# A compressed-interaction tower: block sums in one addition, one short-tile product per super, all layer-1 products split, four banks for D tiles

**Trace summary.** One profiled execution on the slowest core, in us unless ns is written; L12 is line 12 of the kernel. 1 busy time (PEld: TensorE's weight loads), 2 busy tenths in 40 slices (PEclk: granted clock), 3 DMA queues, 4 the chain that ended last, 5 costly groups with the idle time before them and its releaser, 6 DMA issues.

```text
span 882.3 us, 14394 instructions
## 1 busy us (share of the span) xinstructions
PE 850.2 (96%) x3550; PEld 662.3 (75%) x3550; DVE 803.3 (91%) x2648; ACT 681.3 (77%) x2277; POOL 714.3 (81%) x646
## 2 busy tenths in 40 slices
PE   2698999999999999999999999999999999999997
PEld 2376777777777777777777777777777777777775
DVE  3389999999999999999999999999999999999965
ACT  3476788887878888778888877888888787888861
POOL 6387888888888888889888888888888888777751
PEclk8899999999999999999999999999999999999999
DMA  5890624408071441808044170805317080530000
GB/s 185 182 177 3 154 11 94 71 18 148 3 157 8 95 69 29 136 4 158 7 107 58 39 125 4 161 4 118 46 40 124 4 161 3 128 33 1 1 0 1
DMA packets 87830, 63.30 MB, mean 72 GB/s; under 512 B 72385, under 2 KB 78657, under 8 KB 85826
## 3 DMA queue, kind: packets, MB, share of 16 engines
q1 hardware_dynamic: 81410, 56.74, 34.7%
q0 software_dynamic: 4096, 2.11, 1.5%
q10 hardware_dynamic: 2240, 3.54, 1.2%
HBM read 59.00 MB, written 3.36 MB: 71 GB/s over the span
## 4 chain that ended last, share of the span: by engine, by line
PE 93%; DVE 2%; DMA 2%; SPq 1%; POOL 1%; issue 1%; ACT 0%; DVEq 0%
PE P L788 27%; PE P L792 26%; PE P L791 26%; PE acc L773 6%; PE acc L782 2%; PE acc L781 2%; PE acc L783 2%; DVE acc L669 1%; PE acc L768 1%; POOL gathered L392 1%; DMA R<-x_dram 1%; SPq L334 1%; PE acc L841 1%; PE x_ps L841 0%; DMA x_dram<-x 0%
## 5 line engine op out<-in xcount | busy, mean ns | idle before, releaser
L500 ACT ACTIVATE t<-P,xT 128x128 f32<-128x128 f32 x2048 | 582.3, 375 | 116.6 <-PE P L792 109.8
L402 POOL TENSOR_TENSOR t<-t 128x512 f32<-128x512 f32 x384 | 497.1, 1295 | 116.6 <-ACT t L500 103.8
L669 DVE SCALAR_TENSOR_TENSOR acc<-P,xT,acc 128x128 f32<-128x128 f32 x1664 | 471.9, 342 | 36.1 <-PE P L792 35.6
L788 PE MATMUL P<-w_hi,u_hi 128*128 128x512 f32 x1024 | 434.1, 424 | 9.2 <-ACT t L500 3.8
L792 PE MATMUL P<-w_hi,u_lo 128*128 128x512 f32 x1024 | 401.4, 392 | 0.0
L791 PE MATMUL P<-w_lo,u_hi 128*128 128x512 f32 x1024 | 400.5, 391 | 0.0
L788 PEld LDWEIGHTS P<-w_hi,u_hi 128*128 128x128 f32 x1024 | 192.8, 188 | 77.2 <-DVE s_parts L689 16.0
L791 PEld LDWEIGHTS P<-w_lo,u_hi 128*128 128x128 f32 x1024 | 192.9, 188 | 51.4 <-issue 15.1
L792 PEld LDWEIGHTS P<-w_hi,u_lo 128*128 128x128 f32 x1024 | 192.7, 188 | 42.6
L392 POOL DMA_INDIRECT gathered<-tables,rows x128 | 123.3, 964 | 21.7 <-issue 7.5
L410 POOL TENSOR_TENSOR t_sum<-t 128x256 f32<-128x256 f32 x128 | 94.3, 737 | 10.0
(11 more groups left out here) (95 smaller groups left out, 363.3 us busy)
## 6 DMA issues: line engine op xcount, KB each, us to landing
R<-x_dram SPq DMA_DIRECT2D x60, 512.0 KB, 11.2
X<-x_dram SPq DMA_DIRECT2D x60, 256.0 KB, 4.6
w_raw<-w ACTq DMA_DIRECT2D x8, 256.0 KB, 6.4
gathered<-tables,rows POOLq DMA_INDIRECT x128, 2.5
x_dram<-gathered SPq DMA_DIRECT2D x16, 128.0 KB
xT<-x_dram SPq DMA_DIRECT2D x16, 128.0 KB, 10.9
x_dram<-gathered SPq DMA_DIRECT2D x16, 64.0 KB
R<-x_dram SPq DMA_DIRECT2D x4, 256.0 KB, 4.6
```

The lines of the kernel that those rows point to most:

```text
L402: pool.tensor_tensor(total, total, t[:, s, k, :], ALU.add).then_inc(pool_step, 1)
L500: op = act.activation(t[:, b % 2, i, N * j:N * j + N], P[:, a % A_BANKS, N * j:N * j + N], ACT.Copy, scale=x_of(S, e, q, 4 * i + j))
L669: dve.scalar_tensor_tensor(product if step == 4 * HALF - 1 else at, product, x_of(S, e, q, 4 * HALF + step), before, ALU.mult, ALU.add)\
L788: pe.matmul(dst, hi, w1_hi[:, columns], start=True, stop=False)
```

**Timings so far.**

| what | before |
|---|---|
| time, median of 3 runs (lowest to highest) | 883.71 us (882.35 to 884.44) |
| time of the profiled execution, its span | 884.15 us, 882.3 us |
| TensorE matmul busy | 850.2 us, 96% |
| VectorE busy | 803.3 us, 91% |
| GpSimd busy | 714.3 us, 81% |
| ScalarE busy | 681.3 us, 77% |
| TensorE's share of the chain that ended last | 93% |
| mean granted TensorE clock | 0.99 |

**Reference program.**

```python
e = jnp.stack([tbl_0[ids[:, 0]], ..., tbl_31[ids[:, 31]]], axis=1)   # 512 x 32 x 32
x0 = prev = e
for W in (filter_0, filter_1):                 # 32*32 x 128 and 32*128 x 128
    z = jnp.einsum('bhd,bmd->bhmd', x0, prev).reshape(b, h * m, d)
    cur = jax.nn.relu(jnp.einsum('bpd,pn->bnd', z, W[0]))
    prev = cur
    outs.append(cur)
z = jnp.sum(jnp.concatenate(outs, axis=1), axis=-1)       # 512 x 256
h = jnp.concatenate([z, dense_ctx], axis=1)
h = jnp.maximum(h @ W_top1 + b_top1, 0.0)
h = jnp.maximum(h @ W_top2 + b_top2, 0.0)
y = h @ W_top3
```

**Change tried.**

- D tiles have four PSUM banks in place of three; the bank is the one that held products before they were split.
- From the third chunk on (m of 2 and over) all four layer-1 products are of a new kind S: the product is written to SBUF and split into two fp32r parts by ScalarE and VectorE. In the first two chunks all four are of kind F.
- The short product z16 holds both chunks of a super, in different rows, and is made, rounded and split once per super; its matmul is still done for each chunk, with one of two weight tiles.
- The two accumulation chains of all four blocks stay in SBUF; one addition of 128x512 per chunk joins them, ScalarE clips the result at zero, and one VectorE reduction over 128x1024 per super makes the total.
- ScalarE sorts the gathered rows of each super into halves ahead of the write to DRAM, and the loads take contiguous halves; xT comes from a plain copy.
- The positions of nearly all layer-1 pieces are new.

```diff
 A_BANKS = 2
-D_BANKS = 3
+D_BANKS = 4
 ADDS = HALF
-CHAIN = 4 * HALF + 2
-SUM, PART = 4 * HALF, 4 * HALF + 1
+CHAIN = 4 * HALF
...
-Z1_KIND = "VFVF"
+
+Z1_KIND = "SSSS"
 
 X_AT = 0
-Z1_AT = (3, 6, 8, 14)
-Z1_HI_AT = (4, 8, 9, 15)
-Z1_LO_AT = (6, 8, 10, 12)
-Z16_AT = 15
-ROUND_AT = 19
-Z16_LO_AT = 20
-L1_AT = (12, 13, 16, 18, 23)
-U_HI_AT = 23
-U_AT = 24
-U_LO_AT = 26
-S1_AT = {(0, 31): 0, (1, 14): 1}
+Z1_AT = (1, 3, 5, 6)
+Z1_HI_AT = (5, 7, 10, 14)
+Z1_LO_AT = (4, 6, 8, 13)
+Z16_AT = 12
+ROUND_AT = 16
+Z16_LO_AT = 13
+L1_AT = (9, 12, 18, 20, 21)
+U_HI_AT = 21
+U_AT = 22
+U_LO_AT = 25
+S1_AT = {(0, 25): 0, (1, 1): 1}
+
+
+SORT_AT = 5
+SUM_AT = 16
+POS_AT = 20
+RED_AT = 21
...
-    return "F" if m == 0 else Z1_KIND[k]
+    return "F" if m < 2 else Z1_KIND[k]
+
+
+def z16_count(m):
+
+    return m + 1 if m < 2 else m // 2 + 2
...
-    if block == BLOCKS * CHUNKS - 1 and step >= SUM:
-        return CHAIN * block + step + 1
-    if step == SUM:
-        return CHAIN * (block + 1) + 1
-    if step == PART:
-        return CHAIN * (block + 1) + 4
-    if step < 4:
-        return step + 1 if block == 0 else CHAIN * block - 2 + (1, 2, 4, 5)[step]
-    return CHAIN * block + 1 + step
+    return CHAIN * block + step + 1
...
+                wait_count(sp, z1_product, 4 * (2 * S - 2))
+                wait_count(sp, z16_ready, z16_count(2 * S - 3) if S > 1 else 0)
+                sp.wait_ge(x_written, 64 * S)
...
+            def move(S):
+                write_plain(S)
+                sp.wait_ge(sorted_ready, S + 1)
+                for e in range(2):
+                    write_sorted(S, e, x_written)
+                load_x(S)
+                load_xt(S)
...
+            def sort_x(S):
+
+                act.wait_ge(gather_done[S % 2], 16 * GATHERS * (S // 2 + 1))
+                if S > 1:
+                    for e in range(2):
+                        wait_count(act, x0_written[e], 32 if S == 2 else 0)
+                    wait_count(act, x_written, 64 * (S - 2))
+                act.activation(x_sorted[:, S % 2, :, :].rearrange("p e (a q) -> p e a q", q=BLOCKS),
+                               gathered[:, S % 2, :].rearrange("p (a e q) -> p e a q", e=2, q=BLOCKS), ACT.Copy)\
+                    .then_inc(sorted_ready, 1)
...
+            def positive(c):
+
+                act.wait_ge(sum_ready, c + 1)
+                if c % 2 == 0:
+                    wait_count(act, parts_ready, c // 2)
+                act.activation(pos[:, c % 2, :], acc[:, c % 2, 0, :], ACT.Relu).then_inc(pos_ready, 1)
...
                 kind = z1_kind(m, k)
                 if kind == "V":
 
-                    wait_count(dve, z1_lo_vec, z1_count(m, k, "V") - 1)
-                else:
-                    wait_count(dve, l1_step, 5 * (m - 1) + k + 1)
-                if kind == "P":
-                    wait_count(dve, z1_lo_pool, z1_count(m - 1, k, "P"))
+                    wait_count(dve, z1_lo_vec, z1_count(m, k, "VS") - 1)
+                elif m and z1_kind(m - 1, k) == "F":
+                    dve.wait_ge(l1_step, 5 * (m - 1) + k + 1)
+                elif m and kind == "S":
+                    dve.wait_ge(z1_lo_vec, z1_count(m - 1, k, "VS"))
+                elif m and kind == "P":
+                    dve.wait_ge(z1_lo_pool, z1_count(m - 1, k, "P"))
                 dst = zb[:, :] if kind == "V" else z1[:, k, :]
-                dve.tensor_tensor(in_fours(dst), in_fours(x_ps[:, :]), half_of(R[:, S % 2, k, :], m), ALU.mult)\
-                    .then_inc(z1_product, 1)
+                dve.tensor_tensor(dst, x_ps[:, :], R[:, S % 2, m % 2, k, :], ALU.mult).then_inc(z1_product, 1)
 
             def low_z1(m, k):
 
-                dve.wait_ge(z1_hi_ready, z1_count(m, k, "VP"))
+                dve.wait_ge(z1_hi_ready, z1_count(m, k, "VSP"))
                 wait_count(dve, l1_step, 5 * (m - 1) + k + 1)
-                dve.tensor_tensor(z1_lo[:, k, :], zb[:, :], z1_hi[:, k, :].bitcast(F32), ALU.subtract)\
-                    .then_inc(z1_lo_vec, 1)
+                src = zb[:, :] if z1_kind(m, k) == "V" else z1[:, k, :]
+                dve.tensor_tensor(z1_lo[:, k, :], src, z1_hi[:, k, :].bitcast(F32), ALU.subtract).then_inc(z1_lo_vec, 1)
 
             def product_z16(m):
                 S = m // 2
-
-                if m < 2:
-                    dve.wait_ge(*((x0_other, 64) if m == 0 else (x0_loaded[1], 64)))
+                dve.wait_ge(z1_product, 4 * (m + 1))
+
+                if m == 0:
+                    dve.wait_ge(x016_loaded[0], 64)
+                    dve.tensor_tensor(x_ps[:, :], x_ps[:, :], X16[:, 0, 1, :], ALU.mult).then_inc(z16_ready, 1)
+                    return
...
+                dve.tensor_tensor(x_ps[:, :], X16[:, S % 2, 0, :], X16[:, S % 2, 1, :], ALU.mult).then_inc(z16_ready, 1)
...
+            def chain(b, which):
+
+                q = b % BLOCKS
+                return acc[:, b // BLOCKS % 2, which, N * q:N * q + N]
...
                     step = 4 * i + j
-                    at = acc[:, b % 2, N * (j % 2):N * (j % 2) + N]
+                    at = chain(b, j % 2)
                     before = t_sum[:, b % 2, N * j:N * j + N] if step < 2 else at
-                    product = P[:, bank_d(d), N * j:N * j + N]
                     if step >= 2:
                         dve.wait_ge(d_step, chain_count(b, step - 2))
-                    dve.scalar_tensor_tensor(product if step == 4 * HALF - 1 else at, product,
-                                             x_of(S, e, q, 4 * HALF + step), before, ALU.mult, ALU.add)\
-                        .then_inc(d_step, 1)
-                    if step == 1 and b > 0:
-                        add_sum(b - 1)
-                    if step == 3 and b > 0:
-                        add_part(b - 1)
-
-            def add_sum(b):
-                dve.wait_ge(d_step, chain_count(b, 4 * HALF - 1))
-                dve.tensor_tensor(last_product(b), last_product(b), acc[:, b % 2, 0:N], ALU.add).then_inc(d_step, 1)
-
-            def add_part(b):
-                S, e, q = place(b)
-                parts = s2_parts[:, S % 2, :]
-                dve.wait_ge(d_step, chain_count(b, SUM))
-                if (e, q) == (0, 0):
-                    wait_count(dve, s2_summed, S - 1)
-                    dve.tensor_scalar(parts, last_product(b), 0.0, None, ALU.max).then_inc(d_step, 1)
-                else:
-                    dve.scalar_tensor_tensor(parts, last_product(b), 0.0, parts, ALU.max, ALU.add).then_inc(d_step, 1)
+                    dve.scalar_tensor_tensor(at, P[:, bank_d(d), N * j:N * j + N], x_of(S, e, q, 4 * HALF + step), before,
+                                             ALU.mult, ALU.add).then_inc(d_step, 1)
+
+            def add_sums(c):
+
+                dve.wait_ge(d_step, chain_count(BLOCKS * (c + 1) - 1, CHAIN - 1))
+                dve.tensor_tensor(acc[:, c % 2, 0, :], acc[:, c % 2, 0, :], acc[:, c % 2, 1, :], ALU.add).then_inc(sum_ready, 1)
+
+            def add_parts(S, chunks):
+
+                dve.wait_ge(pos_ready, 2 * S + chunks)
+                wait_count(dve, s2_summed, S - 1)
+                src = pos[:, 0:chunks, :].rearrange("p e (q n) -> p n (e q)", n=N)
+                dve.tensor_reduce(s2_parts[:, S % 2, :], src, AX.X, ALU.add).then_inc(parts_ready, 1)
...
                     bb, ii = (d - D_BANKS) // HALF, (d - D_BANKS) % HALF
-                    pe.wait_ge(d_step, chain_count(bb, PART if ii == HALF - 1 else 4 * ii + 3))
+                    pe.wait_ge(d_step, chain_count(bb, 4 * ii + 3))
                 products(P[:, bank_d(d), :], e, q, HALF + i, d_ready, b < BLOCKS)
```

More of the change, by code:

```diff
@@ L122, in sem @@
             return ctx.enter_context(nc.semaphore(name))
-        x0_dram = nc.dram_tensor("x0_dram", [2, F + WRAP, COLS], F32, kind="Internal").ap()
-        x_dram = nc.dram_tensor("x_dram", [SUPERS, F + WRAP, WIDE], F32, kind="Internal").ap()
+        x_dram = nc.dram_tensor("x_dram", [SUPERS, 2, F + WRAP, COLS], F32, kind="Internal").ap()
+        x_plain = nc.dram_tensor("x_plain", [SUPERS, F, WIDE], F32, kind="Internal").ap()
         ind_dram = nc.dram_tensor("ind_dram", [128, SB], F32, kind="Internal").ap()
@@ L130, in build_cin_tower @@
         gathered = sb("gathered", [128, 2, GATHERS * D])
-        x0 = sb("x0", [128, 2, COLS // 4])
+        x_sorted = sb("x_sorted", [128, 2, 2, COLS // 4])
         xT = sb("xT", [128, 2, F, D // 4])
-        X = sb("X", [128, 2, 2, WIDE])
-        R = sb("R", [128, 2, 4, WIDE])
+        X = sb("X", [128, 2, 2, COLS])
+        R = sb("R", [128, 2, 2, 4, COLS])
+        X16 = sb("X16", [128, 2, 2, COLS])
         z1 = sb("z1", [128, 4, COLS])
@@ L146, in build_cin_tower @@
         t_sum = sb("t_sum", [128, 2, 2 * N])
-        acc = sb("acc", [128, 2, 2 * N])
+        acc = sb("acc", [128, 2, 2, BLOCKS * N])
+        pos = sb("pos", [128, 2, BLOCKS * N])
         s2_parts = sb("s2_parts", [128, 2, N])
@@ L154, in build_cin_tower @@
         w0_lo = sb("w0_lo", [128, 4, N], F32R)
```

(123 more changed lines are left out.)

82 lines of the change are left out of this document (30 added, 52 removed).

**Outcome.** The kernel now needs 6.1% more time.

The changed kernel takes 936.89 us (four runs, 935.24 to 937.66) against 883.3 us before: a ratio of 1.0606, 95% interval 1.0592 to 1.0620. It is 53.6 us slower.

The account below looks back on a forecast made before the run. The prediction took TensorE's matmul time to bound the kernel, with VectorE only 4% behind. It summed 883.7 - 8.4 (products changing kind) - 2 (fourth bank) + 1 (start) = 874.3 us and predicted 874.5, between 869 and 882.

Parts of the forecast that it names:

- matmuls set the period: TensorE, steady stretch: never idle, so matmul time sets the 25.6 us period; sixty products changing from F to split save 8.4 us.
- the 8.4 and 2 us forecast together: TensorE: 8.4 us saved by sixty products turned split, some 2 us by the fourth D bank shortening each chunk's first stall.
- VectorE gains only 0.2 us per chunk: VectorE per chunk: loses 1.6 and 0.6 us, gains 1.2, 0.6 and 0.6; of 0.95 us slack about 0.4 stays.
- the fourth bank smooths the bunched work: D banks: a fourth removes most of the stall beginning each chunk, about 0.1 us per chunk, and smooths bunched work.
- The way it could end slower: Bunched products and remainders awaiting ScalarE's rounding cost VectorE over 0.7 us more per chunk: about 890 us; slower's chance 0.10.
- the sum had allowed 1: At the start, two products of the second chunk change kind the other way, for under 1 us; entered as +1.

**Why the prediction was wrong.**

It forecast 874.5 us (869 to 882), faster; the kernel took 936.89 us, slower than the 883.3 before.

**The main cause.** The change moved VectorE's work onto operations whose two inputs both lie in SBUF (120 remainders, 31 wide additions, 16 of the 17 short products), and these collide with GpSimd, which is busy 82% of the time, mostly with adding tiles in SBUF. A remainder is the subtraction that makes the second part of a split product. In the changed kernel the 21 remainders that overlap no addition of GpSimd take 0.679 us, the 99 that do 1.038 on average. VectorE, 96% busy already in the steady stretch, became the limit: a chunk kept it busy for 24.65 us before and for 26.4 after, more than the whole old period of 25.6. With one operand of the remainders taken from PSUM, and no other change than two waits that guard the bank, the changed kernel fell from 936.9 to 908.1 us, 28.8 of the 53.6 us lost. The other way round, the kernel before with only that operand moved to SBUF rose from 882.1 to 897.7 us.

**Step: matmuls set the period, and replacing sixty fp32 matmuls (0.86 us) by three split ones each (0.72) takes off 8.4 us.** Right, where TensorE was free to run. With the closing matmul of each super (the small one that takes up VectorE's reduction) six positions later, the remainders reading one operand from PSUM, the reduced numbers side by side and the wide addition left out, TensorE was busy for 200.00 of 200 us and the period was 25.25 us against 25.6, which is 9.6 us over 28 chunks, close to the 8.4 and 2 us forecast together; the two were not measured apart. The changed kernel never reached that state.

**Step: VectorE gains only 0.2 us per chunk, and 0.4 us of slack stays.** This failed. It is the term that put each operation on 128x512 at 0.60 us from start to start, out of rows in which one operand came from PSUM, and each reduction at two of these, 1.2. In the changed kernel a remainder took 0.975 us on average instead of 0.68, up to 1.83; the wide addition 0.87, up to 2.43; the reduction 1.89. Per chunk these three added 2.5, 0.9 and 0.9 us of busy time (74.9, 26.8 and 29.4 us in all), 4.3 where the sum had 2.4. Some 0.3 of these 1.9 us is that a record is about 0.08 us longer than the distance from start to start. VectorE's busy time as a whole says the same: it rose by 1.7 us per chunk where the sum had 0.2, against a slack of 0.95.

**Step: the fourth bank smooths the bunched work.** Open: no run isolates the banks. TensorE's 6.8 us of idle time in 200 of the changed kernel say nothing of them, as 6.1 of them were spent at the closing matmul.

**Missed altogether: the closing matmul.** It stands at position 24 of TensorE's fixed list and needs the reduction, which VectorE starts at its own position 21, late as it is. TensorE waited 31.1 us there in 15 supers, and after 12 of the 15 waits the granted clock fell, in one of them to 0.54 for 3.7 us, with a matmul every 0.43 us in place of 0.23. The Trainium skill, "TensorE: Matmul & The Clock Gate", section "What's actually happening", says that the array's default state is the throttled one and that activity releases it; these rows agree so far as that in the steady part the clock was low after such waits only, but three waits of the same 2.02 us left it at 1.00. With the closing matmul six positions later the kernel took 912.3 us, 24.6 less. So this is a second cause, but not apart from the first: the wait also halved, to 16.6 us, when only the remainders' operand was taken from PSUM, and when only the closing matmul was moved, 30.5 us of waiting for remainders took its place. The two edits together brought 44.0 us (892.9 us), less than the sum of both, 53.4.

**The way it could end slower** was named in outline: VectorE becomes the limit and the period grows. Its price, 890 us, rested on waits for ScalarE's rounding. Those came to 4.8 us in the whole kernel. The right engine was suspected for the wrong reason, and the chance given, one in ten, was far too low for a slack of 0.4 us in 25.

**What is left.** At 892.9 us, with the closing matmul late and the remainders on PSUM, the kernel is still 10.8 us over the one before. By the profiles, whose spans differ by 8.7 us, only 3.6 us lie in the 28 steady chunks (25.72 us each against 25.59); the rest is at the two ends and was not traced. Some of it may be the edit's own: taking the operand from PSUM made VectorE wait 13.9 us for ScalarE's rounding of the short product, against 3.1 in the changed kernel. Leaving out the wide addition, on top of a relaid reduction that alone gained nothing, took 14.7 us more. How much of that is the addition's own 0.68 us and how much its collision (it took 1.06 us there) was not separated. In that kernel, at 878.7 us, the steady chunks save 9.6 us against the kernel before and 4.3 are lost again at the two ends, where the sum had allowed 1.

**What to carry to other kernels.**

Price a VectorE operation by where its operands lie and by what GpSimd does meanwhile, not by its shape: if GpSimd works in SBUF most of the time, an operand in PSUM is worth keeping, and a bank that holds such an operand has a price when it is given away: 15.6 us here, for two remainders per chunk. When an engine is within a few per cent of the limit, a sum that adds to it needs rows of just the new form, or a wide range. And a wait that shows up large is first a symptom: with 31.1 us of waiting for the reduction taken away, 30.5 us came up at the next thing that the late engine owed.

**What the runs showed of the hardware.**

- Two-input operations on VectorE, 128x512 in fp32, beside a busy GpSimd: 0.673 to 2.427 us with both inputs in SBUF (remainders up to 1.926, the wide addition 2.427), 0.673 to 0.693 for remainders with one in PSUM. With both in SBUF the remainders that overlapped no addition of GpSimd took 0.679 us on average in the changed kernel and 0.676 in the kernel before with that operand moved, the others 1.038 and 1.548. GpSimd pays too: its folds took 0.902 us on average against 0.743 once the remainders read PSUM.
- The reduction did not spread within a kernel (1.884 to 1.895 us in the changed one for the 15 full supers), though its input is in SBUF too and all overlapped additions of GpSimd; it has one input. Between kernels the same instruction differed: 1.89 us where TensorE stood idle beside it, 1.93 to 1.96 where TensorE was busy for about half of it, 1.99 to 2.02 where TensorE ran through. No run says why. Its length follows the stride: with the eight numbers 512 bytes apart it took 2.01 us, side by side 1.21, both beside a TensorE that ran through. ScalarE's write of the same numbers went the other way, from 0.635 to 1.25 us. The Trainium skill, "SBUF — State Buffer", section "Specifications (TRN2)", says that SBUF has lines of 16 bytes and that each crossing to a new line costs; both numbers agree, the read with steps of 512 bytes and the write with steps of 32.
- A wait of 2.03 us on TensorE was enough for a granted clock of 0.54 over the next 3.7 us, but waits of nearly the same length did not always bring it: the clock fell after 10 of 13 waits of 2.02 to 2.03 us, after both of 2.4, and after none of 15 waits of 0.9 to 1.2 us, in the kernel with the remainders on PSUM.
